# Attribute products of a graph attention kernel, issued on 64-row halves of TensorE instead of on all 128 rows

**Profiler page.** The page is one execution under the profiler, slowest core; times in us unless marked ns, Lnnn a source line. Parts: engine busy times, 40 slices in busy tenths (PEclk is TensorE's granted clock), DMA queues, the critical chain, the costliest instruction groups (busy, mean ns, idle before and its releaser), DMA issues. The chain is left out here.

```text
span 3062.3 us, 85211 instructions
## 1 busy us (share of the span) xinstructions
PE 2448.9 (80%) x31941; PEld 2202.3 (72%) x31942; DVE 2063.4 (67%) x5176; ACT 842.3 (28%) x2428; POOL 613.9 (20%) x1022
## 2 busy tenths in 40 slices
PE   2011488888699999957799998999998999938996
PEld 2011488878699999942799998999997999923445
DVE  6899899999444444321788887788887998830002
ACT  0000378888000000000434333333333333300001
POOL 0077777771000000000012112111211010000000
PEclk7555689999799999979799999999999999969996
DMA  1255366676000000058233332333332333248871
GB/s 49 80 162 160 107 219 226 219 237 226 23 2 2 2 2 2 1 229 343 98 121 114 124 126 102 128 126 123 114 122 99 131 137 136 102 175 361 343 316 40
DMA packets 119318, 415.61 MB, mean 136 GB/s; under 512 B 32508, under 2 KB 57912, under 8 KB 96312
## 3 DMA queue, kind: packets, MB, share of 16 engines
q1 hardware_dynamic: 49954, 319.48, 27.7%
q10 hardware_dynamic: 55846, 91.91, 8.4%
q0 software_dynamic: 13312, 1.30, 0.6%
HBM read 318.82 MB, written 93.79 MB: 135 GB/s over the span
## 5 line engine op out<-in xcount | busy, mean ns | idle before, releaser
L2863 PE MATMUL e_z_ps<-e_weighted_hot,e_edge 128*128 128x128 f32 x3900 | 555.9, 284 | 29.8 <-PE e_edge_ps L2849 15.5
L3066 DVE TENSOR_SCALAR e_weighted_hot<-iota_free,att_dst_loc,e_attention 128x128 f32<-128x128 f32 x1950 | 564.4, 351 | 1.2 <-ACT e_attention L2941 0.6
L2843 PE MATMUL e_edge_ps<-e_node_parts,e_hot_in 128*128 128x128 bf16 (+1 forms) x5850 | 540.7, 220 | 11.2 <-POOLq L3032 10.4
L2863 PEld LDWEIGHTS e_z_ps<-e_weighted_hot,e_edge 128*128 128x128 f32 x3900 | 481.3, 193 | 41.3 <-issue 23.9
L2846 PE MATMUL e_edge_ps<-e_node_parts,e_hot_in 128*128 (+1 forms) x5850 | 490.5, 193 | 0.0
L2047 POOL DMA_INDIRECT bucket_slots<-sent_rec,sent_index x416 | 427.2, 1027 | 271.6 <-DVE sent_index L2099 145.0
L2843 PEld LDWEIGHTS e_edge_ps<-e_node_parts,e_hot_in 128*128 128x128 bf16 x5850 | 395.5, 99 | 21.6 <-POOLq L3032 11.8
L2938 ACT COPY e_edge<-e_edge_ps 128x256 f32<-128x256 f32 (+1 forms) x525 | 187.6, 357 | 718.8 <-DVE e_scored L3053 669.4
L2846 PEld LDWEIGHTS e_edge_ps<-e_node_parts,e_hot_in 128*128 128x128 bf16 x5850 | 357.6, 98 | 0.0
L2335 PE MATMUL chip_hop_ps<-fast_parts_even,counts_on_chip 128*128 128x192 bf16 x3125 | 266.0, 249 | 36.4 <-DVE fast_parts_even L2353 25.9
L2335 PEld LDWEIGHTS chip_hop_ps<-fast_parts_even,counts_on_chip 128*128 128x128 bf16 x3125 | 262.9, 99 | 39.4 <-issue 30.5
(11 more groups left out here) (300 smaller groups left out, 3252.0 us busy)
## 6 DMA issues: line engine op xcount, KB each, us to landing
e_hot_in<-hot_rows SPq DMA_DIRECT2D x75, 1664.0 KB, 6.5
by_norm_rows<-weight_rows SPq DMA_DIRECT2D x57, 1600.0 KB, 21.2
by_weight_rows<-weight_rows SPq DMA_DIRECT2D x25, 1600.0 KB, 23.3
hot_rows<-build_hot_out ACTq DMA_DIRECT2D x150, 256.0 KB
weight_rows<-build_w_out ACTq DMA_DIRECT2D x150, 256.0 KB
send_keys<-key_rows SPq DMA_DIRECT2D x16, 1664.0 KB
e_attr_in<-attr_cols SPq DMA_DIRECT2D x75, 224.0 KB, 7.0
bucket_slots<-sent_rec,sent_index POOLq DMA_INDIRECT x416
```

Of the source, the lines that this page charges most:

```text
L2843: nc.tensor.matmul(place[:, D:3 * D], hot_at(r, 0, j), of(j if j < B else b, k, slice(D, 3 * D)), start=(t % 2 == 0 and k == 0), stop=Fals ...
L2863: mm = nc.tensor.matmul(z_ps[:, r, 0:P], edge[:, q, t, :], weighted[:, q, t, :], start=(q == 0 and t == 0), stop=(4 * q + t == J - 1))
L3066: ins = nc.vector.tensor_scalar(weighted[:, q, t, :], g.iota_free[:, :], w.dst_loc[:, bass.ds(tile, 1)], att[:, q, t:t + 1], ALU.is_equal, ...
```

**Starting point.**

| | before |
|---|---|
| median of 3 runs | 3068.78 us (3065.19 to 3070.56) |
| the profiled execution | 3067.29 us, its span 3062.3 us |
| TensorE matmul busy | 2448.9 us (80%) |
| TensorE weight loads busy | 2202.3 us (72%) |
| VectorE busy | 2063.4 us (67%) |
| ScalarE busy | 842.3 us (28%) |
| attribute products L2849 | 1,950, 196.1 us busy, 220 ns each |

**Reference program.**

```python
for l in range(W_node.shape[0]):                 # three layers
    h_in = h
    hx = h @ W_node[l]
    ef = jax.nn.relu(edge_attr @ W_e1[l] + b_e1[l]) @ W_e2[l] + b_e2[l]
    xi = hx[dst]
    xj = hx[src]
    att_in = jnp.concatenate([xi, xj, edge_attr], axis=-1)
    a = jax.nn.sigmoid(jax.nn.relu(att_in @ Wa1[l] + ba1[l]) @ Wa2[l] + ba2[l])
    msg = a * (xj + ef)
    out = jax.ops.segment_sum(msg, dst, num_segments=n) + bias[l]
    out = _layer_norm(out, ln_g[l], ln_b[l])
    if l < W_node.shape[0] - 1:
        out = jax.nn.relu(out)
    h = out + h_in
```

**Modification.** The four attribute products of a group use only the 64 rows of the array in which their tile's 32 attribute rows lie: rows 0 to 63 for tiles 0 and 1, rows 64 to 127 for tiles 2 and 3. Their order becomes 0, 2, 1, 3, so that neighbours in the instruction stream are on different halves and write different PSUM banks. In a group of two tiles both products are on rows 0 to 63, and both write one bank. The rows left out met only zero weights. The number of products, their width and every wait stay.

```diff
-                for t in range(tiles_of(q)):
-                    mm = nc.tensor.matmul(edge_ps[:, s, t, 0:2 * D], attr_in[:, r, q * P:(q + 1) * P], w.attr[:, t, l, :], start=False,
+                for t in (0, 2, 1, 3) if tiles_of(q) == 4 else (0, 1):
+                    half = slice(t // 2 * D, t // 2 * D + D)
+                    mm = nc.tensor.matmul(edge_ps[:, s, t, 0:2 * D], attr_in[half, r, q * P:(q + 1) * P], w.attr[half, t, l, :], start=False,
                                           stop=(t % 2 == 1), skip_group_check=True)
                 mm.then_inc(gathered, 1)
```

**Estimate beforehand.** TensorE was taken to set the pace in the attention loops; 450 groups x 0.11 us saved is 50 us, of which 40 us was taken, giving 3,029 us, range 3,008 to 3,125 us.

**Outcome.** Slower: a run takes 1.6% more time than it did.

The kernel became slower: 3118.14 us in the median (3114.14 to 3126.13) against 3069.35 us for the kernel before beside it, a ratio of 1.0165 with a 95% interval of 1.0141 to 1.0188. The profiled execution took 3120.42 us, its span is 3115.6 us, 53.3 us above the span before. The prediction was 3,029 us, faster; the time lies inside its range but on the side of its rival.

The account below looks back on a forecast made before the run.

Parts of the forecast that it names:

- its rival: At both height changes per group the array empties, costing more than the 0.11 us saved: about 3,165 us; slower 0.40.
- TensorE sets the pace in the attention loops: In the attention loops, about 1,160 us, TensorE is busy 282 of 300 us shown, VectorE 254 us.
- products on different halves stream side by side: Attribute products on different halves and PSUM banks overlap: 4 x 55 ns becomes 2 x 55 ns, 0.11 us less per group.
- going over to halves costs little: Around each group's attribute products, the forecast sum charged nothing for changing height, citing half-width transposes as evidence against draining.
- one pair of rows: After two half-width transposes the next product starts 0.25 us after the first; a change of width, not height.
- The second figure of this rival: About 3,090 us if only a third of the latency at the two height changes per group is exposed.
- VectorE's waits of 73.0 us for the attribute products as a bound on the gain: In the attention loops, VectorE's first score operation waits 73.0 us in all for attribute products; this caps the gain.

**Why the prediction was wrong.**

**The cause.** The kernel took 1.65% longer because every group of tiles now goes from full-height products to half-height ones and back, and at each change TensorE starts no product for about 0.1 us more than between equal ones. Going in costs 97 ns (the first attribute product starts 126 ns after the last gather product, before 29 ns), going out 90 ns (146 ns against 56 ns), and the first float32 product of the message sum takes another 48 ns to the second (213 ns against 165 ns): 235 ns per group of four. Its weight load begins 2 ns ahead of it where it began 54 ns ahead before. That the 48 ns come from this is read off these times, and what inside TensorE causes the two gaps, an emptying array or loads held back, no run separates.

The overlap gives back 98 ns. Net 137 ns in each of 450 groups, and 103 ns in each of 75 groups of two, is 69 us on TensorE.

That the changes of height are what costs was shown from both sides. With four changes per group and the same products the kernel took 3208.9 us in its one execution, 96 us above the changed kernel on that chip. With the attribute products of two groups issued together, four visits to half height per block instead of seven, it was 0.63% above the kernel before instead of 1.65%, while the same rearrangement at full height was 0.20% above it. The new order of the tiles at full height made no difference (ratio 1.0006), and neither did products of 96 rows (1.0006).

**That TensorE sets the pace in the attention loops: right.** The longer groups passed into the time. Of the 69 us, 53 us reached the loops' end. Part of the rest met waits that TensorE already had: it stood 22.3 us ahead of the node transposes until VectorE had the new features, and stands 10.9 us there now. The rows give the line that waits and what for, then us in all, times, and the longest, before and after:

```profile
PE e_node_ps L2874 <- DVE e_h_pair L3114: 22.3, 26, 4.7
```

```profile
PE e_node_ps L2875 <- DVE e_h_pair L3115: 10.9, 4, 4.6
```

**That products on different halves stream side by side: right, and nearly in size.** Two products start 3 to 4 ns apart, the next two 66 ns later, so four start within 70 ns instead of 168 ns; 98 ns were saved where 0.11 us was forecast. That the two also write different PSUM banks was given as a second condition; no run separates it from the halves. The Trainium skill ("TensorE: Matmul & The Clock Gate", Part 3, The mechanism) says that products in different row groups start about 4 ns apart; this trace agrees.

**That going over to halves costs little: wrong, and this step decided the sign.** The sum behind 3,029 us held the overlap's 0.11 us per group and nothing for going to half height and back; that term measured 235 ns per group of four, more than twice the saving. The prediction named an emptying of the array as its strongest rival and gave a slower kernel a chance of 0.40, but set it below the overlap on the strength of one pair of rows: two transposes on half of the columns, followed after 0.25 us by full-width products. Such transposes do come and go at no cost. In the kernel before this was hard to see, as TensorE was idle 0.40 us ahead of them. In the kernel with four changes of height per group they follow without idle time:

```profile
2009.83 1.16 PE L2870 MATMUL e_z_ps<-e_weighted_hot,e_edge 128*128 128x128 f32 x8
2010.83 0.38 PE L2881 MATMUL e_node_ps<-ident,e_h_pair 128*64 128x128 f32 x2
2011.05 0.33 PE L2848 MATMUL e_edge_ps<-e_node_parts,e_hot_in 128*128 128x128 bf16 x3
```

There the first transpose starts 112 ns behind the last product of the message sum, as a full-width gather product does in its place, and the next gather product starts 109 ns behind the second transpose, which itself came 109 ns behind the first (medians). So the rows were read rightly and say nothing of a change of height, which added 97 ns in and 90 ns out. The Trainium skill ("TensorEngine Tiling (Array Packing)", Key Properties) says that changing the tiling mode drains TensorE; for the height this trace agrees, with 97 ns in and 90 ns out.

**The rival's size: too high.** For an array that empties at both changes the prediction took 0.16 us of latency each, 0.32 us for two, which gave 3,165 us. Measured were 187 ns for the two gaps, 235 ns with the exposed weight load. With 0.235 us and the forecast saving of 0.11 us the sum would have been 0.125 us x 450 = 56 us, close to the 49 us measured. The second figure of this rival, 3,090 us if only a third of the latency is exposed, does not follow from its terms: a third of 0.32 us is 0.11 us, just the saving, and would have left the time unchanged.

**VectorE's waits of 73.0 us for the attribute products as a bound on the gain:** no gain came, so it was not tried. They grew to 120.9 us.

**What to carry to other kernels.**

Split small-contraction products over row halves only where many of them stand together. Here a visit to half height costs 235 ns and each four products of 128 columns give back about 100 ns, so four are far too few and eight still lose 24 ns. An estimate from the same distances (a further pair takes 55 ns on halves and 112 ns at full height) puts the gain at ten; it was not run. Where a visit can't be made that long, zero-padded full-height products were the faster form here. When a change puts a new kind of product into a stream, look for a place in the trace where exactly that kind of change occurs, not one like it, and count what stands at both borders, the next weight load too. If there is none, give the change a cost of its own in the sum.

**What the runs showed that was not expected.**

- The overlap needs no alternating order: with products on the lower half twice and then on the upper half twice, four start within 73 ns, against 70 ns with alternating halves and 168 ns at full height. Two on one half, with no others, start 67 ns apart, 10 ns more than at full height.
- At 96 rows the products behave nearly as at 128: 29 ns ahead of the first, 171 ns from first to last of four, 60 ns to the message sum, against 29, 168 and 56 ns. At 64 rows the gaps appear.
- Transposes on 64 of the 128 columns cost nothing on the way in (112 ns) or out (109 ns) where TensorE did not have to wait for them.
- After a change of height the first weight load starts with its product: the load that begins 54 ns ahead of the first message sum in the kernel before begins 2 ns ahead of it in the changed one, and that of the first attribute product 4 ns ahead instead of 28 ns (medians).
